# Routing by sequence pairs and quarters of gates, experts in two parts a group, on one core of a Trainium2

## The chip, the cores and the metric

One core of one Trainium2 chip runs the whole kernel in one launch. The number that counts is the device time of one execution, in microseconds (us). The engines are named as in the profile: PE is TensorE (PEld its weight loads), DVE is VectorE, ACT is ScalarE, POOL is GpSimd, SP is SyncE, which only issues transfers here. Semaphores order the engines against each other; each engine works through its own list of instructions in the order written.

## The reference, cut to what matters

128 sequences of 96 tokens with 64 features: 64 tokens made from an image, 32 of text. Four residual steps follow, each on a layer norm; the change concerns the second, a mixture of eight experts of which each token takes the best two:

```python
h = _L0_tok_ref(x, ...)                       # wavelet maps of the image, resized, projected
h = jnp.concatenate([h, txt], axis=1)         # 128 x 96 x 64
h = h + _L0_attn_ref(_layernorm(h), c)        # a long convolution
h = h + _L0_ffn_ref(_layernorm(h), ...)       # routed experts, below
h = h + _L1_attn_ref(_layernorm(h), ...)
h = h + _L1_ffn_ref(_layernorm(h), ...)

def _moe(tokens, router_w, w1, b1, w2, b2):   # the core of _L0_ffn_ref
    probs = jax.nn.softmax(tokens @ router_w.T, axis=-1)
    rw, re = jax.lax.top_k(probs, 2)
    rw = rw / jnp.maximum(rw.sum(-1, keepdims=True), 1e-12)
    combine = zeros((N, 8)).at[arange(N)[:, None], re].set(rw)
    out = tokens
    for e in range(8):
        y = gelu(tokens @ w1[e] + b1[e]) @ w2[e] + b2[e]
        out = out + combine[:, e:e + 1] * y
    return out
```

Note that `out` starts with the normed tokens, so that h grows by the norm's output as well as by the experts'.

## The kernel before

The kernel is written by hand, engine by engine, in phases with a barrier between any two: front (image and tokens), convolution, routing (`route`), experts, attention, last layer. h stays in SBUF through routing and experts, 96 tokens on the partitions and 128 x 64 values along each.

**Routing.** Sixteen groups of eight sequences. A group passes through a layer norm: sum (L86), centre (L91) on VectorE, square (L97) on ScalarE, power (L102, a sum of the squares) on VectorE, the reciprocal root on GpSimd (L108, L111), scale (L117) on VectorE. The output is split into a rounded high part (ScalarE) and the rest (VectorE, L147), and the two lie side by side, 128 values a sequence. TensorE transposes each sequence (L153, eight transposes of 96 x 128), which puts high over low on 128 partitions: the form in which the experts take their input. ScalarE copies it out of PSUM (L607), SyncE stores it into `xs` (L634), and TensorE multiplies it by the router (L651, eight products of 16 columns); VectorE adds up the two parts of the logits (L579). GpSimd adds the norm's output to h (L628), and the scaling waits for that two groups later.

When all logits are there, VectorE makes the gates in 24 steps on 96 x 1,024 values, each of which waits for the one before: softmax, the best two, their weights (L685 is the first). Sixteen transposes, four copies and four stores (L735) bring them to `gates_dram`; then the phase ends.

**Experts.** 16 products to warm up (L909), then 32 groups of four sequences (384 tokens). The expert width, 8 x 64 = 512, goes in four chunks of 128. Per chunk TensorE makes the up product of high and low weights (L876, L878), and spreads the group's gates over the chunk's rows by a product with a 0/1 matrix (L884); ScalarE does GELU (`hidden_chunk`, L919), VectorE multiplies by the gates (`gate_chunk`, L952), and TensorE makes the down product (L862), two of 64 weight columns, since two sequences of a pair lie on the two halves of the partitions; the bias product (L857) opens the sum. ScalarE copies it (L939), TensorE turns it back (L903), VectorE adds it to h, and the next layer norm follows for the attention phase, whose output is transposed (L893), copied and stored (`xn_dram`, `xt_dram`, L840).

The work is pipelined by the body's stage shifts: body g does group g's up products, g-1's down products, g-2's turning back, g-3's scaling, g-4's transposes. `run_bodies` writes the first and last bodies out, and a loop holds two bodies. TensorE's order in a body: up and spread of chunk 0, turn, up and spread of 1, down of 2 and 3 of the group before, up and spread of 2 and 3, turn back, bias, down of 0 and 1 of this group's predecessor in the next body:

```python
for c in range(CH):
    if within(edge, 1) and c % 2 == 0:
        down(g - 1, 1 - q, c, edge)
        down(g - 1, 1 - q, c + 1, edge)
    if within(edge, 0):
        ...                                    # up, spread of chunk c
    if c == 0 and within(edge, 4):
        ...                                    # turn
    if c == 3 and within(edge, 2):
        ...                                    # turn back
```

An up product waits until GELU has read its PSUM bank (two banks), the spread until the gating of the group before has read its bank (four).

## Time and profile before

| | |
|---|---|
| device time | 991.09 us, median of 989.29, 991.09 and 992.79 |
| the profiled execution | 990.84 us, its span 989.0 us, mean TensorE clock 0.892 |
| PE busy | 817.9 us (83%) |
| DVE busy | 639.7 us (65%) |
| ACT busy | 445.8 us (45%) |
| POOL busy | 232.4 us (24%) |
| transfers | 53.18 MB, 20.9% of 16 engines' span on the main queue |

The span reaches from the first instruction to the last; the execution's own time is a little longer. The page cuts the span into 40 slices of 24.7 us. In the order of the slices: front and convolution (to about 150 us), routing (150 to 268), experts (268 to 449), attention (449 to 760), the last layer. The busy shares are means over these, so each stage has to be looked at by itself. In a row of the timeline the first number is the start in us from the span's start, the second the duration, and the square brackets hold the idle time of the engine ahead of it and what ended it.

### The profile page before, as it was taken

Reading aid. Unit: us, or ns where it says so; the run is one execution under the profiler, and the core shown is the slowest. Engines: PE = TensorE matmul, PEld = TensorE weight load, DVE = VectorE, ACT = ScalarE, POOL = GpSimd, SP = SyncE. Lnnn points to the kernel's source line nnn. Section 1 sums busy time; section 2 is a strip of 40 time slices with the busy share of each in tenths; the row PEclk is TensorE's granted clock in tenths of the full one; section 3 lists DMA queues with packets and bytes.
Section 4 is the critical chain, followed back from the end, with each engine's and each line's share of the span. In section 5 each row is a group of like instructions: output and inputs, shape, how many; then the busy total and the mean of one; then the engine's idle time right before and its main releaser. Section 6 shows DMA issues by size and latency. Waiting matters only on the chain. (4 is left out here: it accounts for less than half of the span.)

```text
span 989.0 us, 19714 instructions
## 1 busy us (share of the span) xinstructions
PE 817.9 (83%) x5464; PEld 588.1 (59%) x5464; DVE 639.7 (65%) x1476; ACT 445.8 (45%) x997; POOL 232.4 (24%) x333
## 2 busy tenths in 40 slices
PE   5992164662299999966999999999996999999996
PEld 5651163552277777742454454454444999999996
DVE  0128878996557777762555555555554777777776
ACT  0003403441155555533556556556554555555553
POOL 4105905761002222220111111111111121121222
PEclk9997575555599999986999999999998999999998
DMA  9637101121001111112222222222220011111111
GB/s 165 126 85 146 24 1 49 80 89 40 34 9 46 45 44 43 44 45 72 65 73 62 57 72 63 56 72 63 56 58 18 18 28 28 32 24 32 32 24 32
DMA packets 108962, 53.18 MB, mean 54 GB/s; under 512 B 90145, under 2 KB 105397, under 8 KB 108934
## 3 DMA queue, kind: packets, MB, share of 16 engines
q1 hardware_dynamic: 101332, 50.70, 20.9%
q10 hardware_dynamic: 7090, 2.11, 1.3%
q8 instruction: 15, 0.25, 0.1%
q0 software_dynamic: 512, 0.02, 0.0%
q14 instruction: 13, 0.11, 0.0%
HBM read 30.99 MB, written 15.52 MB: 47 GB/s over the span
## 5 line engine op out<-in xcount | busy, mean ns | idle before, releaser
L108 POOL TENSOR_TENSOR ln_variance<-ln_power,norm_consts 96x4 f32<-96x4 f32 (+2 forms) x88 | 26.2, 298 | 499.4 <-DVE ln_power L102 499.4
L111 POOL TENSOR_TENSOR ln_rstd<-ln_variance,norm_consts 96x4 f32<-96x4 f32 (+2 forms) x88 | 127.9, 1454 | 6.9
L1166 ACT ACTIVATE attn<-at_scores 96x768 f32<-96x768 f32 x128 | 96.4, 802 | 38.2 <-PE at_scores L1090 38.2
L919 ACT ACTIVATE hidden<-ex_up,up_bias 128x384 f32<-128x384 f32 x128 | 73.9, 579 | 74.3 <-PE ex_up L878 56.6
L1090 PE MATMUL at_scores<-xm,x_scored 64*96 64x384 f32 x512 | 99.5, 507 | 3.6 <-issue 3.0
L1204 DVE COPY xm<-at_xm 128x384 f32<-128x384 f32 x64 | 35.7, 557 | 102.0 <-PE at_xm L1076 102.0
L952 DVE TENSOR_TENSOR gated<-hidden,ex_gate 128x384 f32<-128x384 f32 x128 | 70.1, 552 | 42.2 <-ACT hidden L919 20.9
L1097 PE MATMUL at_ax<-attn,x_tokens 96*64 96x384 f32 x512 | 95.3, 493 | 0.0
L1208 DVE COPY attn_x<-at_ax 128x384 f32<-128x384 f32 x128 | 70.7, 555 | 34.6 <-PE at_ax L1097 31.2
L1372 PE MATMUL la_y<-down_low,hidden_high 128*128 128x256 f32 (+1 forms) x384 | 83.0, 298 | 0.0
L1372 PE MATMUL la_y<-down_high,hidden_high 128*128 128x256 f32 (+1 forms) x384 | 77.9, 285 | 0.4 <-DVE hidden_low L1492 0.3
L1372 PE MATMUL la_y<-down_high,hidden_low 128*128 128x256 f32 (+1 forms) x384 | 77.8, 284 | 0.0
L97 ACT ACTIVATE ln_square<-ln_centred 96x256 f32<-96x256 f32 (+2 forms) x88 | 44.8, 509 | 71.7 <-DVE ln_centred L91 71.7
L1516 DVE TENSOR_REDUCE chosen_output<-la_y 128x64 f32<-128x512 f32 x96 | 66.1, 688 | 5.4 <-PE la_y L1391 2.8
L1090 PEld LDWEIGHTS at_scores<-xm,x_scored 64*96 64x96 f32 x512 | 38.0, 161 | 49.0 <-issue 44.6
L117 DVE SCALAR_TENSOR_TENSOR ln_out<-ln_centred,ln_rstd 96x256 f32<-96x256 f32 (+1 forms) x80 | 52.9, 661 | 18.1 <-DVE h L966 7.4
L1372 PEld LDWEIGHTS la_y<-down_high,hidden_high 128*128 128x128 f32 x384 | 61.8, 190 | 1.1 <-DVE hidden_low L1492 0.8
L1076 PE MATMUL at_xm<-x_projected,score 64*128 64x384 f32 x256 | 54.2, 500 | 8.1 <-DMA x_projected<-xt_dram 7.4
L1372 PEld LDWEIGHTS la_y<-down_high,hidden_low 128*128 128x128 f32 x384 | 59.8, 190 | 0.0
L1372 PEld LDWEIGHTS la_y<-down_low,hidden_high 128*128 128x128 f32 x384 | 59.4, 192 | 0.0
L1097 PEld LDWEIGHTS at_ax<-attn,x_tokens 96*64 96x64 f32 x512 | 31.0, 136 | 44.6 <-ACT attn L1166 17.7
L862 PE MATMUL ex_down<-gated,down 128*64 128x192 f32 x512 | 55.3, 333 | 0.4 <-DVE gated L952 0.4
(160 smaller groups left out, 1659.2 us busy)
## 6 DMA issues: line engine op xcount, KB each, us to landing
xs<-ln_stack SPq DMA_DIRECT2D x16, 384.0 KB, 2.6
x_projected<-xt_dram SPq DMA_DIRECT2D x64, 96.0 KB, 2.4
x_scored<-xt_dram SPq DMA_DIRECT2D x64, 96.0 KB, 2.4
image<-in_x SPq DMA_DIRECT2D x8, 441.0 KB
xn_dram<-ln_out SPq DMA_DIRECT2D x32, 96.0 KB, 1.7
xt_dram<-ln_turned SPq DMA_DIRECT2D x64, 48.0 KB, 2.0
x_tokens<-xn_dram SPq DMA_DIRECT2D x32, 96.0 KB, 2.1
h_dram<-h SPq DMA_DIRECT2D x32, 96.0 KB, 2.0
```

The source lines that it names most:

```text
L111: nc.gpsimd.tensor_tensor(L.rstd[q][:, :], L.variance[q][:, :], consts[0][:, 0:L.nb], ALU.pow).then_inc(L.rstd_ready, 1)
L117: nc.vector.scalar_tensor_tensor(out=out, in0=halves(L.centred[q][:, :], L.nb), scalar=float(D) ** 0.5, in1=over(L.rstd[q][:, :], D), op0= ...
L862: last = nc.tensor.matmul(ps_down[s * D:(s + 1) * D, 0:GT // 2], P["down"][:, c * D:(c + 1) * D], rhs, start=False, stop=(c == CH - 1))
L919: nc.scalar.activation(cols(hidden, c), ps_up[c % 2][:, 0:GT], ACT.Gelu, bias=P["up_bias"][:, c:c + 1]).then_inc(activated, 1)
L952: nc.vector.tensor_tensor(cols(gated, c), cols(hidden, c), ps_gate[c][:, 0:GT], ALU.mult).then_inc(gated_ready, 1)
L1076: last = nc.tensor.matmul(ps_m[:, bank(s)], P["score"][side(s), k * 128:(k + 1) * 128], xp[q][side(s), :], start=True, stop=True)
L1090: last = nc.tensor.matmul(ps_s[b % 2][0:T, bank(s)], x[q][side(s), b * T:(b + 1) * T], mv, start=True, stop=True)
L1097: last = nc.tensor.matmul(ps_x[BANK_OF[b]][side(s), 0:CH * T], xt[q][:, b * D:(b + 1) * D], attn[b][:, s * CH * T:(s + 1) * CH * T], start ...
L1166: nc.scalar.activation(attn[b][:, :].rearrange("p (s n) -> p s n", s=2), ps_s[b % 2][0:T, :].rearrange("p (s n) -> p s n", s=2)[:, :, 0:CH ...
L1208: nc.vector.tensor_copy(ax[q][:, b * CH * T:(b + 1) * CH * T], ps_x[BANK_OF[b]][:, 0:CH * T]).then_inc(kept, 1)
L1372: last = nc.tensor.matmul(ps_y[t][:, 2 * a:2 * a + b - a], h[q][:, tokens], w[:, c * WIDE + a:c * WIDE + b], start=(i == 0), stop=False, s ...
L1516: nc.vector.tensor_reduce(halves(y[q][:, t * D:(t + 1) * D], 2), ps_y[t][:, :].rearrange("p (s n) -> p s n", s=2)[:, :, 0:256].rearrange(" ...
```

## The change

**Routing** is rewritten. A group's normed output is no longer split before it is turned: TensorE transposes pairs of sequences (four transposes of 96 x 128 a group), ScalarE copies the turned tile rounded (`high`), and VectorE subtracts that from the tile in PSUM (`rest`, the low part). The scores are products of these in full fp32 with a router matrix that holds the router twice along its diagonal, two sequences a product, high and low adding up in PSUM; so the router is no longer split, and its memory is cleared first. The scores stay in PSUM, one bank a quarter of 32 sequences. Gates are made a quarter at a time, in 14 steps on 96 x 256, spread over the iterations of the group loop; the two weights come from the tanh of half the gap between the best two scores, and the norm's output is no longer added to h. The stores of `xs` go in four pieces a group, those of the gates in 16 a quarter, one row of `gates_dram` each (now 16 rows by all tokens).

**Experts.** TensorE's body is now: up and spread of all four chunks, residual, turn back, bias and all four downs of the group before, turn. The residual is the norm's output out of `xs`, high and low added by products with a stacked identity matrix (one of 128 columns for the second sequence of each pair, one of 64 for the first), which open the sum in PSUM that the bias and down products go on. Loops hold four bodies (`run_rings`); the gate tiles are a ring of four, loaded two groups ahead. The turned tile is stored one body earlier, and the gated tile is doubled. On VectorE sum, centre and scale of the next norm come first in the body, on ScalarE the copy of the sum and the copy of the turned tile last.

A 64 KB load brings the stacked identity in the front phase.

```diff
 def route(nc, sb, pb, sem, A, P):
+                def first_of_best(k, n, out):
+                    step(k, n, nc.vector.scalar_tensor_tensor(
+                        out=v3(ties), in0=v3(below), scalar=0.0,
+                        in1=P["rank"][:, :].unsqueeze(1).to_broadcast([T, QB, NE]), op0=ALU.is_ge, op1=ALU.mult))
+                    step(k, n + 1, nc.vector.tensor_reduce(rank_top[:, :], v3(ties), axis=AX_X, op=ALU.max))
+                    step(k, n + 2, nc.vector.tensor_tensor(v3(out), v3(ties), over(rank_top[:, :], NE), ALU.is_equal))
+                def take_top(k):
+                    at = ps_logit[k][0:T, 0:QB * NE].rearrange("p (b e) -> p b e", e=NE)
+                    dve.wait_ge(scored, (k + 1) * PER)
+                    step(k, 1, nc.vector.tensor_reduce(top[:, :], at, axis=AX_X, op=ALU.max))
+                    step(k, 2, nc.vector.tensor_tensor(v3(below), at, over(top[:, :], NE), ALU.subtract))
+                    first_of_best(k, 3, first)
...
+                def rest(t):
+                    dve.wait_ge(copied, t + 1)
+                    nc.vector.tensor_tensor(low[t % 2][:, :], ps_turn[t % 2][:, 0:PAIRS * T],
+                                            high[t % 2][:, :].bitcast(F32), ALU.subtract).then_inc(rested, 1)
...
+                norm_sum(nc, dve, L, group(0), 0)
+                for t in range(NRG + 1):
                     if t < NRG:
-                        norm_sum(nc, dve, L, group(t), t % 2)
+                        if t >= 2:
+                            dve.wait_ge(L.normed, t - 1)
                         norm_centre(nc, dve, L, group(t), t, t % 2)
+                    if t + 1 < NRG:
+                        norm_sum(nc, dve, L, group(t + 1), (t + 1) % 2)
+                    if t >= 2:
+                        rest(t - 2)
+                    if t >= 10 and t % PER == 2:
+                        rest_gates(t // PER - 2)
+                    if t >= 6 and t % PER == 2:
+                        take_top(t // PER - 1)
+                    if t >= 6 and t % PER == 3:
+                        take_next(t // PER - 1)
+                    if t >= 6 and t % PER == 0:
+                        weigh(t // PER - 2)
                     if t < NRG:
                         norm_power(nc, dve, L, t, t % 2)
...
+                rest(NRG - 1)
+                take_top(NQ - 1)
+                take_next(NQ - 1)
+                rest_gates(NQ - 2)
+                weigh(NQ - 1)
+                rest_gates(NQ - 1)
...
-                        pool.wait_ge(L.normed, t)
-                        at = P["h"][:, (t - 1) * RB * D:t * RB * D]
-                        nc.gpsimd.tensor_tensor(at, at, xn[(t - 1) % 2][:, :], ALU.add).then_inc(residual, 1)
...
+                def store_part(t, part, i):
+                    to = P["xs"][i * D:(i + 1) * D, t * RB * T:(t + 1) * RB * T].rearrange(
+                        "p (m s t) -> p m s t", s=2, t=T)
+                    for s in range(2):
+                        sp.dma_start(to[:, :, s, :].bitcast(F32),
+                                     part[t % 2][s * D:(s + 1) * D, :].bitcast(F32).rearrange("p (m t) -> p m t", t=T)
+                                     ).then_inc(stored[t % 2], 16)
...
+                def score(t):
+                    pe.wait_ge(rested, t + 1)
...
+                    for m in range(PAIRS):
+                        for part in (high, low):
+                            last = nc.tensor.matmul(at[:, m], part[t % 2][:, m * T:(m + 1) * T].bitcast(F32),
+                                                    P["router"][:, :], start=part is high, stop=part is low)
+                    last.then_inc(scored, 1)
...
                 for t in range(NRG + 1):
                     if t < NRG:
+                        turn(t)
+                    if t >= 8 and t % PER == 0:
+                        turn_gates(t // PER - 2)
+                    if t >= 1:
+                        score(t - 1)
+                turn_gates(NQ - 1)
 def experts(nc, sb, pb, sem, A, P):
+                def residual(g, edge):
+                    if at_least(edge, 1, 1):
+                        pe.wait_ge(copied, g)
+                    x = P["xs"][:, bass.ds(g * GT, GT)]
+                    nc.tensor.matmul(ps_down[:, 0:GH], P["stack_ident"][:, :], of_half(x, 1), start=True, stop=False,
+                                     skip_group_check=True)
+                    nc.tensor.matmul(ps_down[0:D, 0:GH], P["stack_ident"][:, D:2 * D], of_half(x, 0), start=False,
+                                     stop=False, skip_group_check=True)
...
                 def body(g, r, edge):
+                    q = r % 2
+                    if within(edge, 0):
+                        for c in range(CH):
+                            up(g, c, edge)
+                            spread(g, r, c, edge)
+                    if within(edge, 1):
+                        residual(g - 1, edge)
+                    if within(edge, 2):
+                        turn_back(g - 2, q, edge)
+                    if within(edge, 1):
+                        down(g - 1, (r - 1) % RING, edge)
+                    if within(edge, 4):
+                        turn(g - 4, q, edge)
...
@@ ScalarE's body
                     if within(edge, 0):
                         hidden_chunk(g, 0, edge)
+                        hidden_chunk(g, 1, edge)
+                    if within(edge, 3):
+                        norm_square(nc, act, L, g - 3, 1 - q)
+                    if within(edge, 0):
+                        hidden_chunk(g, 2, edge)
+                        hidden_chunk(g, 3, edge)
+                    if within(edge, 1):
+                        act.wait_ge(downed, g)
+                        if at_least(edge, 3, 0):
+                            act.wait_ge(turned_back, g - 2)
+                        nc.scalar.activation(y[1 - q][:, :], ps_down[:, 0:GH], ACT.Copy).then_inc(copied, 1)
                     if within(edge, 4):
                         act.wait_ge(turned, g - 3)
...
-                        nc.scalar.activation(xt[q][:, :], ps_misc[:, 0:GT // 2], ACT.Copy).then_inc(evacuated, 1)
+                        nc.scalar.activation(xt[q][:, :], ps_misc[:, 0:GH], ACT.Copy).then_inc(evacuated, 1)
```

How the order of instructions changes is shown at three places. The first is VectorE in routing's loop, where before every iteration has the same six instructions, of which the first five are these (the names after "waits" are semaphores):

```order
L86 TENSOR_REDUCE ln_total<-h 96x8
L91 SCALAR_TENSOR_TENSOR ln_centred<-ln_total,h 96x512 [waits ln2_summed]
L117 SCALAR_TENSOR_TENSOR ln_out<-ln_centred,ln_rstd 96x512 [waits ln2_rstd,norm_added]
L102 TENSOR_REDUCE ln_power<-ln_square 96x8 [waits ln2_squared]
L147 TENSOR_TENSOR ln_pair<-ln_out,ln_pair 96x8x64 [waits ln2_high]
```

and now, in an iteration that also takes the top of a quarter (one without gate steps has the first three rows and the last two):

```order
L92 SCALAR_TENSOR_TENSOR ln_centred<-ln_total,h 96x512 [waits ln2_summed,ln2_normed]
L87 TENSOR_REDUCE ln_total<-h 96x8
L631 TENSOR_TENSOR ln_low<-route_turn,ln_high 128x384 [waits ln2_copied]
L609 TENSOR_REDUCE top<-route_logit 96x32 [waits router_scored]
L610 TENSOR_TENSOR below_top<-route_logit,top 96x256 [waits gate_step]
L600 SCALAR_TENSOR_TENSOR ties<-below_top,rank 96x256 [waits gate_step]
L603 TENSOR_REDUCE rank_top<-ties 96x32 [waits gate_step]
L604 TENSOR_TENSOR first<-ties,rank_top 96x256 [waits gate_step]
L103 TENSOR_REDUCE ln_power<-ln_square 96x8 [waits ln2_squared,gate_step]
L118 SCALAR_TENSOR_TENSOR ln_out<-ln_centred,ln_rstd 96x512 [waits ln2_rstd,ln2_turned]
```

The subtraction L147 and the logit sum (L579, behind it) are gone; the scaling no longer waits for GpSimd (`norm_added`) but for the transposes, and the rest of the turned tile waits for ScalarE's copy. The power and the scale of the iteration stand behind the five gate steps.

The second place is TensorE in the experts' loop; REGISTER_ALU and ISA are its sequencer's own. Before, from the turn on:

```order
L893 MATMUL ex_misc<-ident,ln_out 128x96 x2
L876 MATMUL ex_up<-xs,up_high 128x384
L878 MATMUL ex_up<-xs,up_low 128x384
L883 REGISTER_ALU
L884 MATMUL ex_gate<-gate_stage,sel 128x384
L851 REGISTER_ALU
L862 MATMUL ex_down<-gated,down 64x192 x2
L851 REGISTER_ALU
L862 MATMUL ex_down<-gated,down 64x192 x2
L874 REGISTER_ALU
L876 MATMUL ex_up<-xs,up_high 128x384
L878 MATMUL ex_up<-xs,up_low 128x384
```

and now, from the wait of the fourth up product on:

```order
L918 REGISTER_ALU
L920 MATMUL ex_up<-xs,up_high 128x384
L922 MATMUL ex_up<-xs,up_low 128x384
L929 REGISTER_ALU
L930 MATMUL ex_gate<-gate_stage,sel 128x384
L937 ISA
L937 MATMUL ex_down<-xs,stack_ident 128x192
L939 MATMUL ex_down<-xs,stack_ident 64x192
L962 MATMUL ex_misc<-ident,expert_sum 96x128 x2
L944 MATMUL ex_down<-gate_stage,down_bias 64x192 x2
L950 MATMUL ex_down<-gated,down 64x192 x8
L973 MATMUL ex_misc<-ident,ln_out 128x96 x2
```

The down products of chunks 2 and 3 stood between the second and the third up product; now three more up products with their spreads stand ahead of these rows, nothing between them, and all eight down products follow in one piece, behind a residual of one 128-column and one 64-column product.

The third place is SyncE in routing, one group and one quarter of gates. Before:

```order
L634 DMA xs<-ln_stack 128x768 [waits ln2_stored] x16
L735 DMA gates_dram<-turned_gates 128x384 [waits gates_copied] x4
```

and now:

```order
L721 DMA xs<-ln_high 64x4x96 [waits ln2_copied]
L721 DMA xs<-ln_high 64x4x96
L721 DMA xs<-ln_low 64x4x96 [waits ln2_rested]
L721 DMA xs<-ln_low 64x4x96
L728 DMA gates_dram<-gates_high 32x96 [waits gates_copied]
L728 DMA gates_dram<-gates_high 32x96 x7
L728 DMA gates_dram<-gates_low 32x96 [waits gates_rested]
L728 DMA gates_dram<-gates_low 32x96 x7
```

Sixteen stores of whole stacked tiles became 64 of quarters of them, and the four gate stores at the end 64, three quarters of them between the groups' stores.

## Rows read from the trace of the kernel before

**Rows 1.** The page's slices: granted clock in tenths, 40 slices of 24.7 us.

```profile
PEclk9997575555599999986999999999998999999998
```

**Rows 2.** By stretch: us; busy PE, PEld, DVE, ACT, POOL; PEclk, DMA, GB/s.

```profile
158.00:232.00 74.00, 46.90 (x254) 40.79 (x252) 64.63 (x86) 32.32 (x61) 51.27 (x45) 0.50 0.20 80
232.50:268.00 35.50, 3.04 (x17) 2.78 (x18) 26.36 (x25) 3.27 (x6) 0.26 (x1) 0.50 0.07 27
273.90:428.20 154.30, 150.18 (x1098) 114.84 (x1096) 116.52 (x264) 86.21 (x209) 33.57 (x56) 1.00 0.16 39
```

**Rows 3.** Timeline of one routing group (start, us, engine, line, operation).

```profile
185.15 2.00 POOL L111 TENSOR_TENSOR ln_rstd<-ln_variance,norm_consts 96x8 f32<-96x8 f32 x1
...
185.70 1.54 PE L153 MATMUL route_turn<-ident,ln_pair 96*128 96x96 f32 x8 [1.16 <-DVE ln_pair L147]
...
186.47 0.69 DVE L91 SCALAR_TENSOR_TENSOR ln_centred<-ln_total,h 96x512 f32<-96x512 f32 x1
...
187.12 1.26 POOL L628 TENSOR_TENSOR h<-h,ln_out 96x512 f32<-96x512 f32 x1
187.25 1.68 DVE L117 SCALAR_TENSOR_TENSOR ln_out<-ln_centred,ln_rstd 96x512 f32<-96x512 f32 x1
187.67 0.62 ACT L97 ACTIVATE ln_square<-ln_centred 96x512 f32<-96x512 f32 x1
...
187.82 1.45 PE L651 MATMUL route_logit<-router,ln_stack 128*96 128x16 f32 x8 [0.58 <-ACT ln_stack L607]
```

**Rows 4.** Timeline, the first scaling of routing.

```profile
155.19 0.69 DVE L117 SCALAR_TENSOR_TENSOR ln_out<-ln_centred,ln_rstd 96x512 f32<-96x512 f32 x1 [0.71 <-POOL ln_rstd L111]
```

**Rows 5.** By line, the logit sum: least, median, most ns, first and last start.

```profile
L579 DVE TENSOR_REDUCE logits<-route_logit x16: 276/280/288, 161.9 to 232.3; 96x64 f32<-96x128 f32 x16
```

**Rows 6.** Timeline of one group in the experts' loop.

```profile
352.29 0.19 PEld L876 LDWEIGHTS ex_up<-xs,up_high 128*128 128x128 f32 x1 [0.28 <-issue]
...
354.27 0.41 DVE L102 TENSOR_REDUCE ln_power<-ln_square 96x4 f32<-96x256 f32 x1
...
355.76 0.32 ACT L939 ACTIVATE expert_sum<-ex_down 128x192 f32<-128x192 f32 x1
...
356.19 0.23 PEld L857 LDWEIGHTS ex_down<-gate_stage,down_bias 128*64 128x64 f32 x4 [0.37 <-issue]
...
357.35 0.19 PEld L876 LDWEIGHTS ex_up<-xs,up_high 128*128 128x128 f32 x1 [0.28 <-issue]
```

**Rows 7.** By line, the experts' gating: busy us, mean ns, idle before.

```profile
L952 DVE TENSOR_TENSOR gated<-hidden,ex_gate 128x384 f32<-128x384 f32 x128 | 70.1, 552 | 42.2 <-ACT hidden L919 20.9 <-PE ex_gate L884 18.4
```

**Rows 8.** Timeline of routing's end and the experts' start.

```profile
233.83 1.22 DVE L685 TENSOR_REDUCE top<-logits 96x128 f32<-96x1024 f32 x1 [1.23 <-PEq L572]
...
263.55 2.25 SPq L735 DMA_DIRECT2D gates_dram<-turned_gates  x4
...
267.78 6.29 PE L909 MATMUL ex_misc<-up_high 128*128 128x512 f32 x16 [2.87 <-PEq L675]
```

**Rows 9.** By tile, the gate stores (columns as in rows 5).

```profile
L735 SPq DMA_DIRECT2D gates_dram<-turned_gates x4: 332/347/365, 263.5 to 265.5; - x4
```

**Rows 10.** By tile, the stores of the experts' turned tile.

```profile
L840 SPq DMA_DIRECT2D xt_dram<-ln_turned x64: 595/608/1132, 297.1 to 446.6; - x64
```

**Rows 11.** Timeline of the experts' first up products.

```profile
273.91 0.34 PE L876 MATMUL ex_up<-xs,up_high 128*128 128x384 f32 x1
...
275.10 0.19 PEld L876 LDWEIGHTS ex_up<-xs,up_high 128*128 128x128 f32 x1 [0.29 <-ACT hidden L919]
275.10 0.44 PE L876 MATMUL ex_up<-xs,up_high 128*128 128x384 f32 x1
```

**Rows 12.** Timeline of the experts' end.

```profile
434.67 0.55 PE L862 MATMUL ex_down<-gated,down 128*64 128x192 f32 x4 [0.39 <-DVE gated L952]
...
444.68 2.54 SPq L840 DMA_DIRECT2D xt_dram<-ln_turned  x4
...
449.11 2.47 SPq L1045 DMA_DIRECT2D x_projected<-xt_dram  x4
```

More of the change, by code:

```diff
@@ L25 @@
 CH = NE * D // 128
+RING = 4
 HID = 256
@@ L550, in route @@
     NRG = B // RB
[L551 to L554 removed]
+    PAIRS = RB // 2
+    QB = 32
+    NQ = B // QB
+    PER = NRG // NQ
+    with ExitStack() as tmp:
         def scratch(name, shape, dt=F32):
@@ L568, in route @@
-        stacked = [sem(f"stack_stored{i}") for i in range(2)]
+        high, low = ([scratch(f"ln2_{n}{i}", [128, PAIRS * T], F32R) for i in range(2)] for n in ("high", "low"))
+        below = scratch("below_top", [T, QB * NE])
+        ties = scratch("ties", [T, QB * NE])
+        first = scratch("first", [T, QB * NE])
+        second = scratch("second", [T, QB * NE])
+        top = scratch("top", [T, QB])
+        rank_top = scratch("rank_top", [T, QB])
+        gap = scratch("gap", [T, QB])
@@ new lines, in weigh @@
+                def weigh(k):
+                    dve.wait_ge(weighed, 2 * (k + 1))
+                    step(k, 12, nc.vector.tensor_tensor(v3(first), v3(first), over(weight[0][:, :], NE), ALU.mult))
+                    step(k, 13, nc.vector.tensor_tensor(v3(second), v3(second), over(weight[1][:, :], NE), ALU.mult))
+                    if k >= 2:
+                        dve.wait_ge(gates_turned, k - 1)
+                    step(k, 14, nc.vector.tensor_tensor(gates[k % 2][:, :].rearrange("p (e b) -> p b e", e=NE),
+                                                        v3(first), v3(second), ALU.add))
@@ L656, in route @@
-        tmp.close()
-        probs = scratch("probs", [T, B * NE])
-        ties = scratch("ties", [T, B * NE])
-        first = scratch("first", [T, B * NE])
-        second = scratch("second", [T, B * NE])
-        top = scratch("top", [T, B])
-        weight = [scratch(f"weight{i}", [T, B]) for i in range(2)]
-        total = scratch("softmax_total", [T, B])
-        gates = scratch("gates", [T, B * 2 * NE], F32R)
-        turned_gates = scratch("turned_gates", [128, B // 8 * T], F32R)
-        gates_stored = sem("gates_stored")
@@ new lines, in turn @@
+                def turn(g, q, edge):
+                    pe.wait_ge(L.normed, g + 1)
+                    if within(edge, 2):
+                        pe.wait_ge(updated, g + 3)
+                    else:
+                        pe.wait_ge(evacuated, g)
+                    for m in range(GB // 2):
+                        last = nc.tensor.transpose(ps_misc[:, m * T:(m + 1) * T], xn[q][:, m * 128:(m + 1) * 128],
+                                                   P["ident"][0:T, 0:T])
+                    last.then_inc(turned, 1)
```

517 lines of the change are left out of this document (245 added, 272 removed).

## The prediction

> **What bounds the kernel now.** I read the page's slices first: the granted clock [rows 1] shows where the kernel's stages begin, and it lies at 0.5 all through routing. A table of busy time by stage came next [rows 2]: routing's loop (158 to 232 us) is VectorE's, 64.63 of 74.00 us busy; its end (232.5 to 268) is a chain of 25 VectorE instructions, 26.36 of 35.50, with nothing beside it; the experts' loop is TensorE's, 150.18 of 154.30, at the full clock. Then the timeline of one routing group [rows 3], to see what it is paced by: GpSimd's residual addition (1.26) holds up the scaling, which takes 1.68 beside it and 0.69 alone [rows 4]. Sixteen groups come every 4.69 us ((232.3 - 161.9) / 15) [rows 5]. In the experts a group takes 5.06 us (352.29 to 357.35) [rows 6]; TensorE waits there mostly for itself: 0.28 to 0.37 idle, put down to "issue", when it goes between a 64-column and a wider tile.
>
> **Routing, the loop.** Removed from VectorE: the split of the normed tile, the logit reduction (0.28) and the wait beside GpSimd's addition. Left per group are sum, centre, power, scale (0.69 each, with about 0.07 of overlap where one does not wait for the one before) and the rest of the turned tile: 128x384 out of PSUM, which the experts' gating shows at 0.55 [rows 7]. These are 3.2 us, but the rest waits: centre, ScalarE's square (0.62) [rows 3], its copy of the turned tile (0.5, bound above by the 0.55 of [rows 7]) come first, so it ends 2.4 after the group's start and the group takes 3.7. Four transposes at 0.19 (eight in 1.54 [rows 3]) are out by 0.9 and are hidden by the square. GpSimd keeps only the sum and power, 2.2 us of 3.7.
>
> The scores become 16 TensorE passes (eight fp32 products; the trace counts two for each, as four for the two fp32 downs of a chunk [rows 12]). Eight products with 96 weight columns take 1.45 us [rows 3], so a pass starts every 0.16 and sixteen need 2.6, with the last one's 0.3 behind. With four transposes TensorE is busy 3.3 of 3.7: close, not the bound. Bounds of the pass: half (the upper clock) to 0.22 (twice the matmul duration shared by fewer overlaps), which would make it the bound at 4.2.
>
> **Gates.** 14 steps a quarter on 256 columns replace 24 of 1.22 on 1,024 [rows 8]. One of 256 columns is 0.41 [rows 6], with the hand-off to itself 0.44: 6.2 a quarter. Three quarters lie in the loop, on VectorE, and cost their full 18.5, with 0.7 for two rests of gates. Each taking of the top waits for the scores of its quarter, which stand behind the next group's transposes: scores end 3.75 after an iteration's start, VectorE is there at 2.4: 1.3 three times, 3.9.
>
> From 156.0 (as now, end of the first scaling [rows 4]): 14 iterations x 3.7 = 51.8, the seventeenth 4.0, in all 55.8; plus 23.1 of gates: 234.9. Then the tail. TensorE still has group 15's transposes, group 14's scores, two gate transposes and, last, group 15's scores: 0.7 + 2.6 + 0.4 + 2.9 = 6.7 with hand-offs: 241.6. Eleven steps (4.8), a rest of gates and three steps (1.7), transposes and copy (1.0): 249.1. SyncE has 24 gate stores left, 0.347 each [rows 9], from 246.8: eight, then sixteen from 249.6 to 255.1. The last issue now stands 2.7 before the experts' start (265.45, from 263.55 + 2.25 less one issue, and 267.78) less queueing, I take 2.3: 257.1. Now it is 267.78 [rows 8]: **10.7 us earlier**.
>
> SyncE's other load: four pieces of the turned tile a group, 64 rows by four strips, where the nearest row (two strips) is 0.61, at worst 1.13 [rows 10]: 2.4 to 4.5 a group, and 1.4 for gates. At 0.61 it is hidden by VectorE's 3.7 plus gates (5.1 on average); at 1.13 it would be just the bound, and end where VectorE does.
>
> **Experts.** The 64-column changes do not go away: the second residual product is 64 columns wide and stands between two wide ones, so a group has four changes as before. What is new per group: (a) four up products in a row on two PSUM banks, so the third waits for GELU of the first. The first group of now shows that case: the third up starts 1.19 after the first and takes 0.10 longer (0.44 against 0.34), where six products of 384 columns (0.17 each, as two of 0.34 overlap) need 1.04 [rows 11]: 0.25, and 0.05 more in the loop, where waits compare with a register: 0.30. Bounds: 0 to 0.6 (a wait at the fourth too). (b) two residual products of 192 columns, 0.09 each: 0.18; bounds 0.1 to 0.7, if each drains the array. (c) gone is the wait of the bias product for ScalarE's copy: 0.37 idle against 0.28 elsewhere, and 0.11 after the copy's end [rows 6]: at most 0.2. Sum 0.28: 5.34 a group. The clock stays full, so nothing else slows. VectorE (116.52 over some 30.5 groups [rows 2], 3.8 of 5.34) covers the rest.
>
> From the first up to the last group's first up it is 154.3 now [rows 2]. In the new order the first group has no down product (twelve products at 0.17 and a wait, 2.3), the second neither turn nor turning back (4.4), the next two no turn (some 0.33 less than 5.34: 5.0 each), then 27 x 5.34 = 144.2: 160.9, so +6.6. The drain gives some back. Now the last down product ends at 435.22 and attention starts at 449.11 [rows 12], since the last turn back stands behind an earlier group's turn, and two groups' four stores of the turned tile come last. In the new order the turn back follows its copy at once and a group's stores come a stage earlier: 8.0 from the last group's first up to the end of its down products, then copy, turn back, addition and five norm instructions (each 0.3 to 0.45, 3.4 with a wait for the reciprocal root), scale and power 0.9, reciprocal root 1.5 (half of 2.00 for half the columns, its addition and hand-offs), scale 0.45, turn and copy 1.0, stores and landing 3.1: 18.3 against 20.9: -2.6. Experts: **4.0 us later**.
>
> Front: one 64 KB load more, two small VectorE steps less; VectorE waits there for images, so nothing.
>
> **Sum.** 10.7 - 4.0 = 6.7. The profiled execution took 990.84 (span 989.0), the median is 991.09: 984.1, so **984**.
>
> **A rule that speaks against it.** In [rows 3] GpSimd's power runs from 185.15 to 187.15 and the centring, inside it, still takes 0.69; GpSimd's addition, from 187.12, does stretch the scaling by 0.99. The Trainium skill (SBUF — State Buffer, "SBUF: two separate sides") says that a VectorE instruction with two SBUF inputs and a GpSimd instruction that reads SBUF exclude each other for the whole instruction, whichever starts first. By that rule the addition's half agrees with the trace, and the power's does not: it would block centre or scale each time. What it would do here: the power starts under the scaling, so the next centre stands behind 2.0 us, 16 times, less the 0.5 that VectorE idles anyway: 24 us, 1008. The trace bears it out for the addition alone: chance 0.03.
>
> **Rivals.** (1) Faster: routing's TensorE gets the upper clock. The scores then take half, the three stalls go (3.5) and the tail is 3.1 shorter: 977.5. Against it: 0.50 in [rows 2] with TensorE busy 46.90 of 74.00; the new loop is a little denser. 0.13. (2) No change: (a) and (b) nearer their upper ends, 0.25 more a group, x 27 = 6.7: 990.8. For it: ScalarE's copies and the turned tile's evacuation now close its queue, and its cycle through GELU, up and turn comes to about 5.2 by itself. 0.18. (3) Slower: that cycle becomes the experts' bound. Place: the evacuation of the turned tile, which stands ahead of the next group's GELU and waits for TensorE's last instructions of the group; price: a group at 5.85, 0.51 more than forecast, 27 x 0.51 = 13.8: 998. It decides from 5.70, where routing's gain is eaten and 3 us more. Against it: the new order has no instruction of VectorE in that cycle. 0.11. (4) Slower: SyncE's stores at 1.6 each, which takes the loop to 7.8 a group: 1,006 or so; nothing shows above 1.13. 0.03.
>
> **How the numbers follow.** Forecast 0.52, between 978 (iterations at 3.6, no wait in (a)) and 988 (PE-bound scores). A measurement here tells 0.3%, 3 us, from none. Faster: 0.13 and nearly all of 0.52: 0.64; no change: (2) and a little of the forecast's end: 0.19; slower: 0.11 + 0.03 + 0.03: 0.17. Eight in ten: 973 to 995.
>
> **What would show it.** Routing groups near 3.7 with VectorE idle 0.5 before the rest; 1.3 idle at each quarter's first maximum; the experts' start near 257; 5.3 a group with a GELU wait at the third up; four idle stretches at 64-column products. Wrong if the experts' group is under 5.0 or over 5.7, or if the routing loop is paced by SyncE or TensorE.

## The result, and the profile after

The changed kernel takes 974.27 us, the median of four runs (971.56 to 975.09), against 990.44 before on the same chip: a ratio of 0.9829, with a 95% interval of 0.9801 to 0.9856. It is 16 us faster, where 7 were forecast; the time lies within the stated range. The profiled execution is the fastest of the four (971.56, span 969.8), so 19.2 us lie between the two traces. The page's slices, granted clock in tenths:

```profile
span 969.8 us, 19716 instructions
...
PEclk9997575555699999979999999999997999999999
```

Routing has the lower clock as before [rows 1], so the rival that gave it the upper one is out. Busy time by stretch, with the columns of [rows 2]: routing's loop, then the experts from the first up product to the last group's first.

```profile
158.00:230.00 72.00, 46.55 (x281) 45.16 (x282) 58.58 (x110) 16.27 (x38) 36.75 (x28) 0.50 0.39 82
260.80:410.50 149.70, 148.43 (x1144) 118.45 (x1143) 118.06 (x266) 92.25 (x208) 33.27 (x56) 1.00 0.16 40
```

The starts of the stages come from rows of the timeline: routing's first sum; the last eight gate stores of routing with the warm-up's first product behind them; the last group's first up product; attention's first load.

```profile
149.67 0.68 DVE L87 TENSOR_REDUCE ln_total<-h 96x8 f32<-96x512 f32 x1 [0.32 <-PEq L432]
```

```profile
250.47 3.67 SPq L728 DMA_DIRECT2D gates_dram<-gates_low  x8
...
255.72 5.25 PE L993 MATMUL ex_misc<-up_high 128*128 128x512 f32 x16 [10.55 <-PEq L590]
```

```profile
410.55 0.42 PE L920 MATMUL ex_up<-xs,up_high 128*128 128x384 f32 x1
```

```profile
428.66 2.46 SPq L1129 DMA_DIRECT2D x_projected<-xt_dram  x4
```

| stage | before | after | moved |
|---|---|---|---|
| up to routing's first instruction | 150.38 | 149.67 | -0.7 |
| routing | 117.40 | 106.05 | -11.4 |
| experts: warm-up products | 6.13 | 5.08 | -1.1 |
| experts: first up to last group's first up | 154.3 | 149.7 | -4.6 |
| experts: drain until attention's first load | 20.9 | 18.1 | -2.8 |
| from there to the end | 539.9 | 541.1 | +1.2 |

(before: [rows 2, 8, 11, 12], and 150.38, the start of routing's first sum in that trace; over the thirteen traces of this document that start lies between 148.9 and 150.8, so the first row shows no change). Routing's time came near the predicted one. The experts were to be 4.0 us longer and are 8.4 shorter; 11.2 of that difference lie in the row "first up to last group's first up" (149.7 measured, 160.9 predicted).

**A routing group** now takes 3.53 us on VectorE (188.10 to 191.63; 3.7 predicted, 4.69 before); the subtraction (L631) waits 0.48 for ScalarE's copy, and the scaling (L118) takes 0.68, where [rows 3] had 1.68.

```profile
188.10 0.69 DVE L92 SCALAR_TENSOR_TENSOR ln_centred<-ln_total,h 96x512 f32<-96x512 f32 x1
...
189.85 0.56 DVE L631 TENSOR_TENSOR ln_low<-route_turn,ln_high 128x384 fp32r<-128x384 f32 x1 [0.48 <-ACT ln_high L677]
...
190.92 0.68 DVE L118 SCALAR_TENSOR_TENSOR ln_out<-ln_centred,ln_rstd 96x512 f32<-96x512 f32 x1
...
191.63 0.69 DVE L92 SCALAR_TENSOR_TENSOR ln_centred<-ln_total,h 96x512 f32<-96x512 f32 x1
```

**A group of the experts** takes 4.95 us (341.37 to 346.32; 4.947 on average over 19 groups), against 5.06 in [rows 6] and 5.34 predicted. TensorE's row, with one row of its weight loads:

```profile
341.37 0.42 PE L920 MATMUL ex_up<-xs,up_high 128*128 x1
...
342.72 0.19 PEld L920 LDWEIGHTS ex_up<-xs,up_high 128*128 128x128 f32 x1 [0.38 <-ACT hidden L1003]
342.73 0.45 PE L920 MATMUL ex_up<-xs,up_high 128*128 x1
...
343.88 0.25 PE L937 MATMUL ex_down<-xs,stack_ident 128*128 x1
...
343.97 0.26 PE L939 MATMUL ex_down<-xs,stack_ident 128*64 x1
...
344.06 0.38 PE L962 MATMUL ex_misc<-ident,expert_sum 128*96 128x128 f32 x2
...
344.37 0.55 PE L944 MATMUL ex_down<-gate_stage,down_bias 128*64 128x192 f32 x4
...
344.75 1.47 PE L950 MATMUL ex_down<-gated,down 128*64 128x192 f32 x16
...
346.15 0.39 PE L973 MATMUL ex_misc<-ident,ln_out 96*128 96x96 f32 x2
...
346.32 0.42 PE L920 MATMUL ex_up<-xs,up_high 128*128 x1
```

Read it by starts, not by the idle in brackets. The residual's 64-column product (343.97) starts 0.09 after the wide one and the turning back 0.09 after it, which is half of the 0.17 from one up product of 384 columns to the next: no loss on either side. The third up product (342.73) does wait for GELU, as forecast. TensorE's rows of the group of [rows 6] in the kernel before, for its two pieces of down products:

```profile
353.74 0.87 PE L862 MATMUL ex_down<-gated,down 128*64 128x192 f32 x8
...
354.54 0.44 PE L876 MATMUL ex_up<-xs,up_high 128*128 x1
...
355.69 0.38 PE L903 MATMUL ex_misc<-ident,expert_sum 128*96 128x128 f32 x2
...
356.57 0.85 PE L862 MATMUL ex_down<-gated,down 128*64 128x192 f32 x8
...
357.35 0.44 PE L876 MATMUL ex_up<-xs,up_high 128*128 x1
```

They take 0.80 and 0.78 there, and all in one piece 1.40 now (344.75 to 346.15). One group's pieces in four traces, start to start, in us:

| piece of a group | before | addition moved only | downs split | after |
|---|---|---|---|---|
| 12 up and spread products | 2.49 | 2.50 | 2.39 | 2.51 |
| residual, turning back, bias, with their wait | 0.88 | 1.38 | 0.86 | 0.87 |
| down products | 1.58 | 1.55 | 1.55 | 1.40 |
| turn | 0.11 | 0.11 | 0.17 | 0.17 |
| group | 5.06 | 5.54 | 4.97 | 4.95 |

(The two in the middle are experiments below; the residual is missing before. The group with the downs split is one of three in four; every fourth takes 0.1 more.)

### The profile page after: what moved, and what is told of

It is laid out like the page before. It is cut to its first block and busy times, and to the rows that moved or that the text cites. A ratio compares the mean times of both kernels' runs of the same rounds, so it can differ in the third digit from the quotient of the medians.

```text
span 969.8 us, 19716 instructions
## 1 busy us (share of the span) xinstructions
PE 820.0 (85%) x5584; PEld 600.5 (62%) x5584; DVE 618.1 (64%) x1495; ACT 436.1 (45%) x976; POOL 219.9 (23%) x321
## 3 DMA queue, kind: packets, MB, share of 16 engines
q10 hardware_dynamic: 7234, 2.18, 1.4%
## 5 line engine op out<-in xcount | busy, mean ns | idle before, releaser
L109 POOL TENSOR_TENSOR ln_variance<-ln_power,norm_consts 96x4 f32<-96x4 f32 (+2 forms) x88 | 32.0, 363 | 480.6 <-DVE ln_power L103 480.6
L1288 DVE COPY xm<-at_xm 128x384 f32<-128x384 f32 x64 | 35.7, 558 | 101.2 <-PE at_xm L1160 101.2
L1003 ACT ACTIVATE hidden<-ex_up,up_bias 128x384 f32<-128x384 f32 x128 | 69.5, 580 | 8.1 <-PE ex_up L922 5.8
L1524 ACT ACTIVATE marks<-logits_now,largest_logit 128x8 fp32r<-128x8 f32 x96 | 28.9, 301 | 56.5 <-DVE largest_logit L1589 56.5
L920 PE MATMUL ex_up<-xs,up_high 128*128 (+1 forms) x128 | 49.3, 385 | 1.3
```

Of the source, the lines that this page charges most:

```text
L920: nc.tensor.matmul(ps_up[c % 2][:, 0:GT], P["up_high"][:, c * 128:(c + 1) * 128], x, start=True, stop=False)
L1003: nc.scalar.activation(cols(hidden, c), ps_up[c % 2][:, 0:GT], ACT.Gelu, bias=P["up_bias"][:, c:c + 1]).then_inc(activated, 1)
```

## The experiments

My theory after the result: the idle time that the profile writes to a weight load as "issue" is not what TensorE loses. By the starts of the products the old order's passages between 64-column and wider products cost 0.09 to 0.12 each beside the up and spread products, and 0.18 a group in the downs, and these went away with the new order. The rival is the prediction's count: each such change costs 0.28, and four are left. Where a run has one time only, it is read by its trace: four times of the changed kernel already lie 3.5 us apart.

**The residual made wide.**

```diff
-  nc.tensor.matmul(ps_down[0:D, 0:GH], P["stack_ident"][:, D:2 * D], of_half(x, 0), ...)
+  nc.tensor.matmul(ps_down[:, 0:GH], P["stack_ident"][:, D:3 * D], of_half(x, 0), ...)
```

> The changed kernel, with the second residual product made 128 columns wide (64 of them zero), so that no 64-column tile stands between the up products and the turning back. As the prediction counted (each change between a 64-column and a wider tile costs about 0.28 us), a group of the experts' loop should fall from 4.94 us to about 4.4. By the starts of the products in the changed kernel's trace, where the product behind this one starts 0.09 later as in an undisturbed row, it stays at 4.94 within 0.03.

Measured: 4.968 a group over 19 groups (973.75 us). TensorE's timeline there, the two residual products and the turning back:

```profile
345.26 0.25 PE L937 MATMUL ex_down<-xs,stack_ident 128*128 x1
...
345.35 0.28 PE L939 MATMUL ex_down<-xs,stack_ident 128*128 x1
...
345.46 0.38 PE L962 MATMUL ex_misc<-ident,expert_sum 128*96 128x128 f32 x2
```

The starts are 0.09 and 0.11 apart, and the group does not fall. The prediction's step (this product makes a pair of changes that cost time) is wrong.

**Bias and down products made wide, and all downs on one half.**

```diff
-  last = nc.tensor.matmul(ps_down[side(s), 0:GH], P["down"][:, c * D:(c + 1) * D], ...)
+  last = nc.tensor.matmul(ps_down[:, 0:GH], P["down_wide"][:, c * 128:(c + 1) * 128], ...)   # first run
+  last = nc.tensor.matmul(ps_down[side(0), 0:GH], P["down"][:, c * D:(c + 1) * D], ...)      # second run
```

> The changed kernel, with the bias and the down products 128 columns wide on a matrix of zeros, so that no 64-column product is left but the residual's; the experts add nothing but the residual here. If the width of the tile makes the loss at the two places that are left (0.18 and 0.28 of idle put down to issue, ahead of the bias and of the turn), both idle times go; a group falls by 0.1 to 0.4 from 4.94. If the loss comes with the format (each of these products counts as two in the trace) or if the idle weight load is no loss of TensorE at all, the idle times may move but the group stays within 0.1 of 4.94.

> The changed kernel with all eight down products written to the lower half of the partitions (the second sequence's sum lands on the first's). In the run with 128-column downs a product counted as two took 0.33 where a 64-column one takes 0.17. If two 64-column products run side by side on the two halves of the array, this run's downs start every 0.164 as the wide ones did and the group rises by about 1.3 to 6.2; if a 64-column product simply takes half of a wide one, they start every 0.082 and the group stays at 4.95.

Measured: groups of 6.27 and 6.24 us (1,014.81 and 1,014.12). TensorE's timeline of the wide run, from the turning back to the next group, and then the narrow products on one half:

```profile
341.23 0.38 PE L963 MATMUL ex_misc<-ident,expert_sum 128*96 128x128 f32 x2
...
341.45 0.82 PE L945 MATMUL ex_down<-gate_stage,down_wide 128*128 128x192 f32 x4
...
342.11 2.76 PE L951 MATMUL ex_down<-gated,down_wide 128*128 128x192 f32 x16
...
344.71 0.33 PE L974 MATMUL ex_misc<-ident,ln_out 96*128 96x96 f32 x2
...
344.82 0.42 PE L921 MATMUL ex_up<-xs,up_high 128*128 x1
```

```profile
341.25 2.76 PE L950 MATMUL ex_down<-gated,down 128*64 128x192 f32 x16
...
343.94 0.20 PEld L973 LDWEIGHTS ex_misc<-ident,ln_out 96*128 96x128 f32 x2 [0.28 <-DVE ln_out L118]
```

Both answers written for the first run failed: the group rose by 1.3. The second run gave the first of its two answers. A 64-column pass is no cheaper than a wide one. In the changed kernel's 1.47 us two of them run side by side, because the two sequences' sums lie on different halves; on one half the same narrow products take 2.76. The Trainium skill says so (TensorE: Matmul & The Clock Gate, "Part 3: Packing small matmuls — row/col tiling": small products at different column places run at the same time; its measured cases are 32 columns wide), and 1.47 against 2.76 agrees. The wide run also tells what the two places with idle cost. No weight load waits there ahead of the bias or the turn; from the turning back to the bias it takes 0.22, where the changed kernel takes 0.31 beside 0.18 of idle. From the first turn to the next up product it takes 0.11, where the changed kernel takes 0.17; and its sixteen passes take 2.60 (342.11 to 344.71), where the narrow ones on one half take 2.69 (341.25 to 343.94). So the change from 64 columns to wider costs about 0.15, beside 0.28 of idle. The idle overstates the loss by about two, but there is a loss.

**The old order of the down products, in the new kernel.**

```diff
   for c in range(CH):
+      if c == 2 and within(edge, 1):
+          down(g - 1, (r - 1) % RING, edge, (2, 3))
       up(g, c, edge); spread(g, r, c, edge)
-  residual(g - 1, edge); turn_back(g - 2, q, edge); down(g - 1, ...)
+  residual(g, edge); turn_back(g - 2, q, edge); down(g, r, edge, (0, 1))
```

> The changed kernel, with the down products in two pieces again: residual, bias and chunks 0 and 1 at the end of a group's body, chunks 2 and 3 between the second and the third up product of the next; ScalarE's copy of the sum moves ahead of the third GELU. By the starts: the wait of the third up product for GELU goes (0.33 with the slow start behind it), but two more passages between up and down products come (0.09 and 0.11 to 0.12, and 0.18 in the downs): 4.94 to 5.05 a group. As the prediction counted, the number of changes is the same as in the changed kernel but for one pair (0.56) and the wait goes (0.30): 4.6 to 5.2, with idle of 0.28 at each.

Measured: 4.999 over 19 groups, 979.16 us. Both answers allow this group; the pieces tell them apart. The GELU wait is gone, but the passages bring as much. TensorE's timeline from the down products of chunks 2 and 3 on:

```profile
342.40 0.52 PEld L950 LDWEIGHTS ex_down<-gated,down 128*64 128x64 f32 x8 [0.25 <-issue]
342.40 0.87 PE L950 MATMUL ex_down<-gated,down 128*64 128x192 f32 x8
...
343.20 0.44 PE L920 MATMUL ex_up<-xs,up_high 128*128 x1
...
345.22 0.82 PE L950 MATMUL ex_down<-gated,down 128*64 128x192 f32 x8
...
345.97 0.39 PE L974 MATMUL ex_misc<-ident,ln_out 96*128 96x96 f32 x2
```

The two pieces take 0.80 (342.40 to 343.20) and 0.75 (345.22 to 345.97), all in one piece 1.40: 0.15 for the second piece. The up and spread products take 2.39, where they would take 2.18 without the GELU wait (2.51 less 0.33: 0.22 of wait and 0.11 of slow start, by the starts at 342.73 in the changed kernel): 0.21 more. One more piece of downs thus costs 0.36 a group, where the prediction's count has 0.56 for its pair of changes. Of the 4.8 us that the experts take more here than in the changed kernel (177.8 against 173.0), 1.4 are the warm-up's and some 1.4 the loop's; the rest lies in fill and drain.

**Only the addition moved, and only routing left as it was.** One run (f1_addition_moved, whose edit is shown) takes the kernel before and does nothing but move GpSimd's addition into two residual products ahead of the bias. The other (e5_old_routing) takes the changed kernel's experts with the old routing, less the addition.

```diff
-  nc.gpsimd.tensor_tensor(at, at, xn[(t - 1) % 2][:, :], ALU.add).then_inc(residual, 1)
-  dve.wait_ge(residual, t - 2)
+  nc.tensor.matmul(ps_down[:, 0:GT // 2], P["stack_ident"][:, :], xo[:, :, 1, :], start=True, ...)
+  nc.tensor.matmul(ps_down[0:D, 0:GT // 2], P["stack_ident"][:, D:2 * D], xo[:, :, 0, :], ...)
```

> Routing of the kernel before, but without GpSimd's addition to h, with the experts of the changed kernel (the gates loaded from the old layout). By the prediction's terms the experts are 4.0 us longer than before (185.3 from their first product to attention's first load, where before has 181.3); by the starts of the products they are 7 to 8.4 shorter, 173 to 174. For routing: if the addition held up the scaling, as the 1.68 beside it against 0.69 says, a group falls from 4.69 to 3.8 (sum, centre, scale, power 0.69 each, split 0.72, logit sum 0.28), 14 us; if the addition only filled a wait that is there anyway, it stays above 4.4.

> The kernel before with one thing changed: GpSimd's addition to h is gone, and the two residual products open the sum in the old order of the experts. Routing as in the run with the old routing without the addition: 105.3 us in place of 117.4, 12 shorter. Experts: 0.18 more a group if the residual costs its 0.09 each (5.23, 5.8 us in all), 985 in sum, 5.5 below before; if the move of the addition were the whole of the change, 974. By the prediction's count of 64-column changes the second residual product adds nothing to what the bias makes, so 985 too; what this run tells is the share of the move alone.

Measured: with the old routing 969.81 us in one run, routing 105.3, experts 173.0. A routing group falls to 3.93 ((219.5 - 160.5) / 15):

```profile
184.39 1.63 POOL L112 TENSOR_TENSOR ln_rstd<-ln_variance,norm_consts 96x8 f32<-96x8 f32 x1
185.08 0.69 DVE L92 SCALAR_TENSOR_TENSOR ln_centred<-ln_total,h 96x512 f32<-96x512 f32 x1
...
186.06 0.69 DVE L118 SCALAR_TENSOR_TENSOR ln_out<-ln_centred,ln_rstd 96x512 f32<-96x512 f32 x1 [0.29 <-POOL ln_rstd L112]
```

```profile
L581 DVE TENSOR_REDUCE logits<-route_logit x16: 280/280/287, 160.5 to 219.5; 96x64 f32<-96x128 f32 x16
```

So once the addition is gone, the rewriting of routing (pairs, quarters, fp32 scores) as it stands brings no time: 106.05 with it, 105.3 without. Taking the addition out gives all that routing gained. The rewriting with the addition left in was not run. The rewritten group is shorter (3.53 against 3.93), but the new gates wait for the scores and their stores end late: the two runs on these terms below give 2.1 and 4.8 back, and with both routing takes 99.6.

With the addition moved alone: 992.01 us, a ratio of 1.0012 (1.0002 to 1.0021): nothing gained. Routing is 105.4 there too, but the experts take 194.6, and 5.54 a group:

```profile
344.63 0.38 PE L905 MATMUL ex_misc<-ident,expert_sum 128*96 128x128 f32 x2
...
345.27 0.35 PE L852 MATMUL ex_down<-xs,stack_ident 128*128 x1 [0.26 <-ACT expert_sum L941]
...
345.45 0.25 PE L854 MATMUL ex_down<-xs,stack_ident 128*64 x1
...
345.63 0.55 PE L858 MATMUL ex_down<-gate_stage,down_bias 128*64 128x192 f32 x4
...
346.01 0.82 PE L863 MATMUL ex_down<-gated,down 128*64 128x192 f32 x8
```

I had expected 5.23. In the old order the residual stands in one piece with the bias behind the wait for ScalarE's copy: 0.64 from the turning back to the first residual product, then 0.18 and 0.18 from each residual product to the next start (0.09 and 0.09 in the new order). From the turning back to the downs it is 1.38, and 0.87 in the changed kernel, where the copy is done long before. So the new order of the experts is what lets the addition be moved: 5.54 to 4.95.

**No residual.**

```diff
-  nc.tensor.matmul(ps_down[:, 0:GH], P["stack_ident"][:, :], of_half(x, 1), start=True, ...)
-  nc.tensor.matmul(ps_down[0:D, 0:GH], P["stack_ident"][:, D:2 * D], of_half(x, 0), ...)
```

> The changed kernel without the two residual products: the bias product opens the sum, and the norm's output is left out of h. By the prediction's term (b) and by the starts (0.09 each) a group falls by 0.18 from 4.95 to 4.77. If TensorE's row is not the chain that sets the group (a cycle through ScalarE's copy and GELU), it stays at 4.95.

Measured: 4.771 over 20 groups, 969.61 us. The term (b) was right to the hundredth, and TensorE's row, its wait for GELU included, sets the group.

**Three banks for the up products.**

```diff
-  ps_up = [pb(f"ex_up{i}", [128, 512]) for i in range(2)]
-  ps_gate = [pb(f"ex_gate{i}", [128, 512]) for i in range(CH)]
+  ps_up = [pb(f"ex_up{i}", [128, 512]) for i in range(3)]
+  ps_gate = [pb(f"ex_gate{i}", [128, 512]) for i in range(3)]
```

> The changed kernel, with three PSUM banks for the up products and three for the spread gates (fourth chunk back in the first bank) in place of two and four. If the third up product's wait for GELU of the first is a loss of its own (0.22 and 0.11 of slow start a group), a group takes 4.6 and the time falls by 9 to 10 us below the changed kernel, to 964 to 966. If ScalarE's or VectorE's chain sets the group instead (GELU four times 0.58, square, two copies: 3.4 busy), the wait only moves to the fourth product or to the spread of the fourth, and the group stays at 4.85 to 4.95.

Measured: 966.59 us, a ratio to before of 0.9757 (0.9732 to 0.9781); 4.686 a group. The GELU wait was a loss of its own (0.26 a group), as the prediction's (a) said; in some groups a smaller one comes at the fourth spread, which now needs the bank of the first:

```profile
345.89 0.19 PEld L934 LDWEIGHTS ex_gate<-gate_stage,sel 128*128 128x128 f32 x1 [0.17 <-DVE gated L1039]
```

**Two terms of routing.**

```diff
-  if t >= 6 and t % PER == 2: take_top(t // PER - 1)         # ahead of power and scale
+  if t >= 6 and t % PER == 2: take_top(t // PER - 1)         # behind the scale (first run)
...
-  take_top(NQ - 1); take_next(NQ - 1); rest_gates(NQ - 2)
+  rest_gates(NQ - 2); take_top(NQ - 1); take_next(NQ - 1)    # second run, in which
+  act.dma_start(P["gates"][i * 4 + e, ...], gates_high[...])  # ScalarE issues the last high rows
```

> The changed kernel, with the first five gate steps of a quarter moved behind power and scale of their iteration. The prediction's term of 1.3 us at each quarter's first maximum (three in the loop) should go, since power and scale (1.3) fill it: VectorE waits there under 0.2, and routing is 3.5 to 4 us shorter. If the scores are held up by something that moves along with VectorE (the turn waits for the scale), the wait stays and nothing is gained.

> The changed kernel, with routing's end in another order: the rest of the third quarter's gates goes ahead of the last quarter's steps, and ScalarE issues the eight stores of the last quarter's high gates while SyncE issues the low. If the end is SyncE's queue (24 stores of 0.46 us from 243.15 to 254.1), experts start 4 to 5 us earlier; if it is the landing of the last store, under 1.

Measured: 973.18 us and routing 104.0 for the first, 967.92 and 101.2 for the second. The idle time of VectorE ahead of a quarter's first maximum, in the changed kernel and in the first run (us, times):

```profile
  PE route_logit L769: 5.9, 4
```

```profile
  PE route_logit L769: 4.2, 1
```

The one that is left is the last quarter's; the 1.7 between them are three waits of 0.6, not of 1.3 as predicted, so the move gave 2.1 and not 3.5. SyncE's queue was the end, as predicted: 4.8 us.

**All together,** with the spread of the fourth chunk behind the turning back:

```diff
   for c in range(CH):
       up(g, c, edge)
-      spread(g, r, c, edge)
+      if c < 3: spread(g, r, c, edge)
   residual(g - 1, edge); turn_back(g - 2, q, edge)
+  spread(g, r, 3, edge)
```

> The changed kernel with the three PSUM banks, the first five gate steps behind the scale, routing's end in the other order, and the spread of the fourth chunk behind the turning back. The single gains are 7.7 (three banks), 2 (gate steps), 4.8 (routing's end); the spread's move should take the rest of the wait that the three banks left at the fourth chunk (4.69 to 4.62 a group, 2 us): 974.3 - 16.5 = 958. If the fourth spread now comes too late for VectorE's fourth gating (the gating then ends after the down products of the chunk want it), the group rises above 4.75 and the time stays over 961.

Measured: 957.46 us (956.37 to 959.19), a ratio to before of 0.9664 (0.9651 to 0.9677): faster than both kernels, and within 1 us of what was expected. Routing takes 99.6, the experts 165.2, a group 4.63:

```profile
340.28 0.42 PE L931 MATMUL ex_up<-xs,up_high 128*128 x1
...
344.91 0.42 PE L931 MATMUL ex_up<-xs,up_high 128*128 x1
```

## Why the prediction was right on routing and wrong on the experts

**Routing: the mechanism right, the sum right in part by luck.** Predicted 10.7 us earlier, measured 12.1 (255.72 against 267.78), of which 0.7 are the front's. The wait for the copy, the passes of the scores and the gate steps came as worked out. Three terms were off. A group takes 3.53, not 3.7, and the three waits at the quarters' maxima 0.6 each, not 1.3; so the last quarter's first maximum came 3.8 us before the 241.6 of the prediction:

```profile
237.77 0.42 DVE L609 TENSOR_REDUCE top<-route_logit 96x32 f32<-96x256 f32 x1 [4.17 <-PE route_logit L769]
```

SyncE gave most of that back: 0.46 for a gate store (eight in 3.67), where 0.347 was taken from four larger ones. (The 2.7 between the last issue and the experts' start is 2.3 by its own two numbers, 267.78 less 265.45, and 2.3 is what the sum uses.) What the prediction did not see is that of the three things it removed from VectorE's loop the addition alone is worth as much as all: by the old routing without it the rest of the rewriting is even.

**Experts: the step that failed is "The 64-column changes do not go away: the second residual product is 64 columns wide and stands between two wide ones, so a group has four changes as before."** It sits under (a) to (c), and it failed in two places. The residual's 64-column product makes no change that costs time (0.09 to either side; made wide, the group does not fall). And in the new order up and spread products run in one piece and so do the downs: with the wait of (a) included, ups and spreads take 2.51 against 2.49, where the prediction had 0.30 more, and the downs take 0.18 less, where it had nothing. (a) itself was right (0.30 predicted; 0.33 by the starts, 0.26 gained with three banks), (b) was right (0.18 predicted and measured), and so was (c) (residual, turning back and bias together 0.87, where 0.88 and the residual's 0.18 would be 1.06: 0.19 gone; 0.2 predicted). Sum: 0.02 + 0.18 - 0.19 - 0.18 + 0.06 for the turn = -0.11 a group, where +0.28 stood: 0.39 x 27 = 10.5 of the 12.4 us that the experts differ.

The misreading came ahead of the sum: "TensorE waits there mostly for itself: 0.28 to 0.37 idle, put down to "issue"" [rows 6]. These are rows of the weight loads: ahead of the load at 357.35, idle for 0.28, the eight down products that started at 356.57 still run, to 357.42. By the starts of the products, a passage loses 0.09 to 0.12 beside the up products and about 0.09 in its piece of downs.

**The drain** was right: 18.3 predicted, 18.1. The warm-up products are chance: 5.1 us in this trace, 5.2 to 6.5 in the experiments'. The sixteen are the same, and start every 0.43 us while the granted clock is 0.50 (1.2 GHz) and every 0.23 once it is 1.00 (2.4 GHz); what differs is after how many the clock rises, 6 in this trace and 13 in that of the split downs. With them the profiled execution flatters the change, and the median's 16 us is the figure to use.

**The rivals.** SyncE's stores of the turned tile took 0.59 to 0.82 each (median 0.62), not the 1.6 of the fourth rival. The cycle through ScalarE's copies did not become the bound: without the residual the group fell by just what TensorE saved. The rule on GpSimd and VectorE excluding each other: with the old routing less the addition, GpSimd's power runs from 184.39 to 186.02 and the centring inside it takes 0.69, as in [rows 3]. Of the rule in the Trainium skill (SBUF — State Buffer, "SBUF: two separate sides") the runs bear out only the addition's half; for the power the measurement decides against it.

**Left open:** from attention's first load to the end the ten traces with the new routing take 540.8 to 543.1 us, the three with the old 539.7 to 539.9. Nothing in that stage was changed, and no run tells why. Open too is what makes an up product's slow start (0.26 to 0.29 to the next start, in place of 0.17): it also stands behind the wide products of the run with wide downs (344.82 to 345.08), so it is not the width alone.

## What to carry to other kernels

Price a passage between two kinds of TensorE work by the starts of the products on both sides of it; the idle time of the weight loads overstates it (0.28 beside about 0.15, 0.18 beside 0.09). When work is moved to a busy engine, the place in its queue decides: the same two residual products cost 0.18 a group behind a copy that was long done, and 0.48 behind one that was awaited, which ate the whole gain. And test the parts apart before crediting a rewriting: here one removed addition gives all that routing gained.

## What the runs showed of the hardware

Two fp32 products of 64 weight columns whose outputs lie on different halves of the partitions run side by side: sixteen passes in 1.47 us, and in 2.76 on one half or with 128 columns. Between fp32 products the change from 64 columns to wider costs about 0.15 us and the change back about 0.09, by the starts in two runs that differ in the width; a 64-column product of the residual between two wide ones costs nothing beyond its 0.09. The same sixteen warm-up products took 5.1 to 6.5 us to the first up product from one execution to the next, as the granted clock rose from 0.50 to 1.00 after 6 to 13 of them.
